# Another order of a visit in the narrow layers, half of a convolution on TensorE, one stream of sparse tiles

**Trace summary.** How to read it: one execution, slowest core, us unless ns; L and a number is a source line. 1 busy time by engine, 2 the same in 40 slices (tenths; PEclk the granted TensorE clock), 3 DMA queues, 4 the chain that set the end, 5 groups by cost and what they waited for, 6 DMA issues and landing times. The chain is left out here.

```text
span 5217.2 us, 105214 instructions
## 1 busy us (share of the span) xinstructions
PE 4335.3 (83%) x41600; PEld 3396.4 (65%) x41676; DVE 3160.3 (61%) x5361; ACT 2315.9 (44%) x4075; POOL 1096.7 (21%) x813
## 2 busy tenths in 40 slices
PE   6999999999986337999977999998697999994167
PEld 4676767676753225888845788886485888884055
DVE  4777777777735664444343667765465667666833
ACT  2454545454523112444332666664334666662033
POOL 1334344444314420000030011100321011100022
PEclk9999999999987667999988999999798999997578
DMA  2111111111100003433100111110011111112075
GB/s 65 39 44 39 45 38 46 38 45 39 47 19 16 4 12 93 112 111 110 45 28 26 42 39 38 38 40 19 11 45 41 38 39 39 38 38 97 2 285 173
DMA packets 223148, 276.87 MB, mean 53 GB/s; under 512 B 34148, under 2 KB 192619, under 8 KB 221804
## 3 DMA queue, kind: packets, MB, share of 16 engines
q1 hardware_dynamic: 215820, 251.65, 16.3%
q0 software_dynamic: 6880, 18.85, 1.7%
HBM read 250.86 MB, written 29.88 MB: 54 GB/s over the span
## 5 line engine op out<-in xcount | busy, mean ns | idle before, releaser
L534 POOL TENSOR_TENSOR b_e_sum<-b_e_sum,b_e 128x1024 f32<-128x1024 f32 (+1 forms) x176 | 422.4, 2400 | 738.6 <-ACT b_e L740 738.6
L1247 DVE TENSOR_REDUCE b_max_parts<-b_maxima 128x4 f32<-128x1024 f32 (+1 forms) x448 | 497.7, 1111 | 112.0 <-PE b_maxima L1089 101.8
L839 DVE TENSOR_TENSOR b_eL<-b_e,b_eH 128x1024 fp32r<-128x1024 f32 (+1 forms) x208 | 446.0, 2144 | 120.5 <-ACT b_eH L743 119.1
L1216 ACT ACTIVATE b_e<-b_scores 128x1024 f32<-128x1024 f32 (+1 forms) x416 | 405.1, 1021 | 149.5 <-PE b_scores L1110 149.5
L740 ACT ACTIVATE b_e<-b_pair 128x1024 f32<-128x1024 f32 (+1 forms) x208 | 212.9, 1024 | 434.0 <-PE b_pair L603 434.0
L1259 DVE TENSOR_TENSOR b_e_of_both<-b_e 128x1024 f32<-128x1024 f32 x192 | 235.2, 1225 | 279.9 <-ACT b_e L1216 279.9
L792 DVE TENSOR_REDUCE b_max_parts<-b_pair 128x1 f32<-128x1024 f32 (+1 forms) x256 | 252.1, 987 | 209.9 <-PE b_pair L577 209.9
L603 PE MATMUL b_pair<-b_qH,b_kHX 128*128 128x512 f32 (+1 forms) x832 | 346.2, 416 | 5.0 <-DVE b_qS L807 2.6
L1062 PE MATMUL b_kv<-b_cX,b_w_hi 128*128 128x256 f32 (+1 forms) x896 | 260.4, 302 | 94.5 <-ACT b_values L1202 72.2
L1106 PE MATMUL b_scores<-b_q_of_pair,b_keys 32*128 32x128 f32 x6656 | 315.2, 301 | 8.8 <-ACT b_e L1216 7.5
L180 PE MATMUL b_proj<-w_out,feat_T 128*128 128x256 f32 (+1 forms) x528 | 144.2, 421 | 189.3 <-PEq L87 189.3
(11 more groups left out here) (542 smaller groups left out, 11724.1 us busy)
## 6 DMA issues: line engine op xcount, KB each, us to landing
b_raw<-in_ctx_tiles_dram SPq DMA_DIRECT2D x192, 256.0 KB, 2.8
b_raw<-in_ctx_tiles_dram SPq DMA_DIRECT2D x208, 224.0 KB, 2.5
b_w<-in_l_experts_dram SPq DMA_DIRECT2D x64, 384.0 KB, 10.8
b_ctx_for_stats<-in_ctok_dram SPq DMA_DIRECT2D x96, 193.0 KB, 2.5
b_ctx_tok<-in_ctok_dram SPq DMA_DIRECT2D x96, 192.0 KB, 2.7
b_xT<-in_ctxT_dram SPq DMA_DIRECT2D x48, 256.0 KB
slots_x<-zero_rows SPq DMA_DIRECT2D x94, 128.0 KB, 1.8
b_x_in<-slots_x SPq DMA_DIRECT2D x94, 128.0 KB, 2.9
```

The lines of the kernel that those rows point to most:

```text
L534: nc.gpsimd.tensor_tensor(es[0:KT[n], u, :], es[0:KT[n], u, :], e[0:KT[n], s, :], ALU.add).then_inc(es_added, 1)
L839: nc.vector.tensor_tensor(eL[r, s, :], e[r, s, :], eH[r, s, :].bitcast(F32), ALU.subtract).then_inc(eL_ready, 1)
L1216: nc.scalar.activation(e[0:n, s, o, :].rearrange("p (c r n) -> p r c n", c=KD, r=PAIRS), Q[0:n, :, o, :, :], ACT.Exp).then_inc(exp_done, 1)
L1247: nc.vector.tensor_reduce(mx[:, half * 4:half * 4 + 4, (v + ahead) % VISITS], M[:, :, :].rearrange("p x (y n) -> p (x y) n", y=2)[:, :, 0: ...
```

**Timings so far.**

| what | value |
|---|---|
| time, median of 3 | 5219.63 us (5219.52 to 5234.64) |
| the profiled execution | 5219.0 us, span 5217.2 us |
| busy: PE, DVE, ACT | 4335.3, 3160.3, 2315.9 us |
| 3000 to 3250 us (narrow layer): PE, DVE, ACT busy, granted clock | 236.79, 174.44, 155.85 us of 250, 1.00 |
| first scores of the third layer's visits, last | 2887.7, 3618.8 us |
| DVE's share of a split: low part of the first rows, of the last rows | 0.41, 0.42 us |
| two exponentials of a visit (ACT) | 1.94 us |
| the convolution: first copy to first projection | 4830.29 to 4937.36 us |
| product of the S4D powers: mean of six steps (64 to 2048 elements), each of four multiplications and two sums | 0.85 us |
| between the groups of sparse tiles, PE waits for new rows | 5.02 us |

**Task.**

```python
# cross attention of layers 3 and 4: 16 heads of 16, 1601 keys per batch
q = x @ w_q + b_q; k = context @ w_k + b_k; v = context @ w_v + b_v
scores = jnp.einsum('bqhd,bkhd->bhqk', q, k) * scale
out = jnp.einsum('bhqk,bkhd->bqhd', softmax(scores), v) @ w_o + b_o
# S4D: a causal convolution of length 64, per feature
K = 2.0 * jnp.einsum('dn,dnl->dl', C, exp(dtA[:, :, None] * t)).real
y = irfft(rfft(x_t, n=2 * L) * rfft(K, n=2 * L)[None])[:, :, :L]
y = gelu(y) @ W.T + b
# two groups of 32 experts, top 2 of each, on 1024 tokens
xs = x2[tok]                                   # sorted by expert
ys = ragged_dot(silu(ragged_dot(xs, wg)) * ragged_dot(xs, wu), wd)
out = zeros.at[tok].add(ys * weight)
```

**Modification.**

- In a visit TensorE did scores, pooling, (shift), values of v+9, maxima half 0, keys of v+10, maxima half 1. It now does maxima half 0, scores, maxima half 1, keys of v+10, pooling, (shift), values of v+10.
- ACT did exponentials, values, split of v+11, keys. It now does exponentials, keys, split of v+11, values.
- DVE did the sum of the two tiles of e, maxima half 0, split of v+11, maxima half 1. It now does maxima half 0, half 1, split of v+11, then the sum.
- A maxima matmul used 128 rows, half of them zeros. It now uses the 64 rows that count, alternating between the two halves of the array and the two banks of `M`.
- The last doubling of the S4D powers makes the real part alone.
- Of the convolution, DVE does one chunk, in two accumulators and over exactly the columns that a tap reaches; TensorE does the other, by a diagonal matrix for each tap that ACT writes.
- The sparse tiles of both groups go through one stream, with 6 output buffers instead of 4, and 4 spare expert slots instead of 3.

```diff
# max_part on TensorE
-                    for j in range(4):
+                    for j in (0, 2, 1, 3):
+                        rows = slice(j // 2 * 64, (j // 2 + 1) * 64)
                         last = nc.tensor.matmul(M[:, j // 2, j % 2 * 2 * P:j % 2 * 2 * P + width],
-                                                qb[:, k % 2, (half * 4 + j) * P:(half * 4 + j + 1) * P],
-                                                kb[:, (v + ahead) % VISITS, half, 0:width], start=True, stop=True)
+                                                qb[rows, k % 2, (half * 4 + j) * P:(half * 4 + j + 1) * P],
+                                                kb[rows, (v + ahead) % VISITS, half, 0:width], start=True, stop=True)
# TensorE, a visit
                 def body(i, c, v):
+                    max_part(i, c, v, 8, 0)
                     if c >= 0:
                         scores(i, c, v)
-                        if c or v:
-                            pool_values(i, c, v, 1)
+                    max_part(i, c, v, 8, 1)
+                    project_keys(i, c, v, 10)
+                    if c >= 0 and (c or v):
+                        pool_values(i, c, v, 1)
                     if v == 6 and -1 <= c < BATCH - 1:
                         shift_rows(i, c, v)
-                    project_values(i, c, v, 9)
-                    max_part(i, c, v, 8, 0)
-                    project_keys(i, c, v, 10)
-                    max_part(i, c, v, 8, 1)
+                    project_values(i, c, v, 10)
# ScalarE, a visit, after the exponentials
-                    values_out(i, c, v, 9)
+                    keys_out(i, c, v, 10)
                     split_context(i, c, v, 11)
-                    keys_out(i, c, v, 10)
+                    values_out(i, c, v, 10)
# VectorE, a visit
                 def body(i, c, v):
+                    max_part(i, c, v, 8, 0)
+                    max_part(i, c, v, 8, 1)
+                    split_context(i, c, v, 11)
                     if v == 0 and c >= 1:
                         take_pooled(i, c - 1)
                     if v == 6 and -1 <= c < BATCH - 1:
                         shift_out(i, c, v)
                     if c >= 0:
                         add_tiles(i, c, v)
-                    max_part(i, c, v, 8, 0)
-                    split_context(i, c, v, 11)
-                    max_part(i, c, v, 8, 1)
# the convolution: TensorE and ScalarE for chunk 1
+                for s in range(SEQ):
+                    pe.wait_ge(diag_ready, s + 1)
+                    for first in (0, half):
+                        a = max(first, s)
+                        if a >= first + half:
+                            continue
+                        last = nc.tensor.matmul(y_ps[:, a:first + half, :].rearrange("p n b -> p (n b)"), diag[:, s % DIAGS, :],
+                                                xs[:, a - s:first + half - s, :].rearrange("p n b -> p (n b)"),
+                                                start=(s == 0), stop=(s == first + half - 1))
+                    last.then_inc(multiplied, 1)
...
+                    nc.scalar.activation(diag[:, s % DIAGS, :], m.ident[:, :], ACT.Copy, scale=kern[:, 1, s:s + 1]).then_inc(diag_ready, 1)
# VectorE for chunk 0
-                            nc.vector.scalar_tensor_tensor(yc, xpad[:, c, :, bass.ds(SEQ - i, reach)],
-                                                           kern[:, c, bass.ds(s, 1)], yc, ALU.mult, ALU.add).then_inc(summed, 1)
+                    dve.wait_ge(summed[s % 2], s // 2)
+                    nc.vector.scalar_tensor_tensor(part, x[:, :, 0:SEQ - s], kern[:, 0, s:s + 1], part,
+                                                   ALU.mult, ALU.add).then_inc(summed[s % 2], 1)
# the sparse tiles
-    X, Y, R, SPARE = 8, 4, 8, 3
+    X, Y, R, SPARE = 8, 6, 8, 4
-            for g in range(2):
-                for j in range(GROUP_TILES + 3):
-                    for behind, stage in stages:
-                        if 0 <= j - behind < GROUP_TILES:
-                            stage(g, j - behind)
+            for n in range(2 * GROUP_TILES + 3):
+                for behind, stage in stages:
+                    if 0 <= n - behind < 2 * GROUP_TILES:
+                        stage(*divmod(n - behind, GROUP_TILES))
```

More of the change, by code:

```diff
@@ L981, in maxima_uses @@
                     continue
+                yield from [(c, k, "m0"), (c, k, "m1")] * exists(c, k, 8)
                 yield from [(c, k, "shift")] * (k == 6 and -1 <= c < BATCH - 1)
-                yield from [(c, k, "m0"), (c, k, "m1")] * exists(c, k, 8)
         uses = Uses([x for c in range(-2, BATCH) for x in maxima_uses(c)], [], 0, [])
@@ L1154, in _ @@
                 project_keys(0, -2, 5, 9)
+                project_values(0, -2, 5, 9)
                 def body(i, c, v):
+                    max_part(i, c, v, 8, 0)
                     if c >= 0:
                         scores(i, c, v)
-                        if c or v:
-                            pool_values(i, c, v, 1)
+                    max_part(i, c, v, 8, 1)
+                    project_keys(i, c, v, 10)
+                    if c >= 0 and (c or v):
+                        pool_values(i, c, v, 1)
                     if v == 6 and -1 <= c < BATCH - 1:
                         shift_rows(i, c, v)
-                    project_values(i, c, v, 9)
-                    max_part(i, c, v, 8, 0)
-                    project_keys(i, c, v, 10)
-                    max_part(i, c, v, 8, 1)
+                    project_values(i, c, v, 10)
                 each_visit(pe, body)
@@ L1206, in _ @@
                 keys_out(0, -2, 5, 9)
+                values_out(0, -2, 5, 9)
                 def body(i, c, v):
@@ L2316, in _ @@
                 n = 1
-                while n < SEQ:
+                while 2 * n < SEQ:
                     yr, yi = (x[:, :, :].unsqueeze(2).to_broadcast([P, KD, n, N2]) for x in (zr, zi))
@@ L2321, in _ @@
                     n *= 2
-                    if n < SEQ:
-                        product(u[F], qr[F], zr[F], zi[F], zr[F], zi[F], spare)
-                        together(nc.vector.tensor_copy(zr[F], u[F]), nc.vector.tensor_copy(zi[F], qr[F]))
+                    product(u[F], qr[F], zr[F], zi[F], zr[F], zi[F], spare)
+                    together(nc.vector.tensor_copy(zr[F], u[F]), nc.vector.tensor_copy(zi[F], qr[F]))
+                yr, yi = (x[:, :, :].unsqueeze(2).to_broadcast([P, KD, n, N2]) for x in (zr, zi))
+                together(nc.vector.tensor_tensor(temps[0][:, :, :, :], Vr[:, :, 0:n, :], yr, ALU.mult),
+                         nc.vector.tensor_tensor(temps[1][:, :, :, :], Vi[:, :, 0:n, :], yi, ALU.mult))
+                together(nc.vector.tensor_tensor(Vr[:, :, n:SEQ, :], temps[0][:, :, :, :], temps[1][:, :, :, :], ALU.subtract))
                 chain.step(nc.vector.tensor_reduce(kern[:, :, :], Vr[:, :, :, :], AX.X, ALU.add))
@@ L2335, in causal_convolution_block @@
     ctx, sb, ps, sem = scope(nc, m)
+    DIAGS = 4
     with ctx:
-        xpad = sb("xpad", [P, KD, BATCH, 2 * SEQ])
-        y = sb("y", [P, KD, TOK])
-        loaded, padded, zeroed, summed, copied = (sem(x) for x in ("loaded", "padded", "zeroed", "summed", "copied"))
+        y = sb("y", [P, 2, TOK])
+        xs = sb("x_by_time", [P, SEQ, BATCH])
+        diag = sb("diagonals", [P, DIAGS, P])
+        y_ps = ps("y_ps", [P, SEQ, BATCH])
+        loaded, cleared = sem("loaded"), sem("cleared")
+        summed, joined = [sem(f"summed{k}") for k in range(2)], sem("joined")
+        by_time, diag_ready, multiplied = sem("by_time"), sem("diag_ready"), sem("multiplied")
         with engines_block(nc, m) as block:
@@ L2349, in _ @@
             def _(pool):
-                for c in range(KD):
-                    nc.gpsimd.memset(xpad[:, c, :, 0:SEQ], 0.0).then_inc(padded, 1)
-                nc.gpsimd.memset(y[:, :, :], 0.0).then_inc(zeroed, 1)
+                nc.gpsimd.memset(y[:, 1, :].rearrange("p (b n) -> p b n", b=BATCH)[:, :, 0:1], 0.0).then_inc(cleared, 1)
+            @block.tensor
+            def _(pe):
+                pe.wait_ge(by_time, 1)
+                half = SEQ // 2
+                for s in range(SEQ):
[8 more added lines that the diff above has]
+                    last.then_inc(multiplied, 1)
@@ L2354, in _ @@
             @block.scalar
             def _(act):
[L2356 to L2360, removed]
+                nc.scalar.copy(xs[:, :, :], m.xnT[:, 1, :].rearrange("p (b n) -> p n b", b=BATCH)).then_inc(by_time, 1)
@@ new lines, in _ @@
+                for s in range(SEQ):
+                    if s >= DIAGS:
+                        act.wait_ge(multiplied, s - DIAGS + 1)
+                    nc.scalar.activation(diag[:, s % DIAGS, :], m.ident[:, :], ACT.Copy, scale=kern[:, 1, s:s + 1]).then_inc(diag_ready, 1)
+                act.wait_ge(multiplied, SEQ)
+                nc.scalar.activation(m.featT[:, 1, :].rearrange("p (b n) -> p n b", b=BATCH), y_ps[:, :, :], ACT.Gelu)
```

(28 more changed lines are left out.)

**Forecast.** The prediction took the narrow layers to decide, bound by a new loop through DVE, TensorE and ACT of 7.2 us a visit against 6.5. 5219.6 + 141 - 57 = 5304 us; predicted 5300, range 5215 to 5365.

**After the run.** Change in run time: +3.4%.

The changed kernel took 5408.1 us (median of 4 runs, 5399.5 to 5416.8) against 5227.1 us (5219.5 to 5236.6) for the kernel before in the same comparison: a ratio of 1.0345, interval 1.0317 to 1.0374. It is slower by about 180 us. The profiled execution has a span of 5397.7 us against 5217.2.

The account below looks back on a forecast made before the run.

Parts of the forecast that it names:

- the loop and its price: Narrow layers: the new orders close a loop of 7.2 us against 6.5; seven visits take 51.8 us against 47.6, +121 us.
- TensorE might also lose clock, which would only add: Narrow layers: TensorE, idle for a fifth of each visit, might lose clock and add time; no size given.
- the extras of a batch: Narrow layers: DVE's pooled sums, reciprocal, outputs and all maxima now lie in the loop; counted within 51.8 us for seven visits.
- the beginning of the two layers: The first nine visits of each narrow layer were to add 20 us.
- the sum of 5304 us: Whole kernel: 5219.6 us, plus 141 for the narrow layers, minus 57 saved elsewhere.
- the later stages: Convolution, next projection, shorter last product and single sparse stream: together -57 us.
- The convolution's stage: Convolution shared by TensorE (about 57 us) and DVE (about 48): the stage falls from 107 to some 64 us, -43.
- the shorter last product: The last product, made shorter, saves 3 operations of 2.3 us, -7 us.
- the single sparse stream: Sparse tiles in one stream: saves 5 us of the refill.
- The 2 us for a projection that starts on a higher clock: The projection behind the convolution starts on a higher clock: -2 us.
- TensorE's saving by pairs: Narrow layers: pairing 64-row matmuls saves TensorE some 0.4 us a visit.
- the way to the other side: If ACT's split need not wait behind the keys, TensorE's work bounds a visit at 5.8 to 6.0 us: about 5000 us.

**Why the prediction was right on the direction and wrong on the size.**

**The main cause.** The new order of a visit makes the kernel slow. Put alone into the kernel before, it took it from 5228.3 to 5459.0 us; the whole change with only the order put back took 5159.5 us instead of 5408.1. It closes a chain through DVE: its split of the context stands ahead of the sum of e (the two tiles of exponentials), the sum ahead of the next reduction of maxima half 0, half 1 on TensorE waits for that reduction, the keys come behind half 1, and ACT splits the next piece only behind emptying and casting the keys; for that split DVE waits. Once around took 7.18 us in the trace, against about 6.5 us for the chain of before. With ACT's split moved ahead of the keys and nothing else changed, the kernel took 5234.4 us; with DVE's sum moved ahead of its split, 5282.0 us.

**Right: the loop and its price.** The prediction named this chain and put it at 7.2 us, and a batch of seven visits at 51.8 us. With TensorE's clock kept at full by redundant matmuls, a batch took 52.1 us.

**Wrong: the clock was left out of the sum.** The step that failed is "TensorE might also lose clock, which would only add", which got no term. In each batch TensorE waited once 2.1 to 2.2 us and once 2.8 us for VectorE; behind both the granted clock fell to its lower level, 1.2 GHz, for some 3.4 us, and since half 1 and keys lie in the loop, the loop grew. A batch took 54.3 us. Filling those two waits with redundant keys kept the clock at full, and took 61 us off the kernel. The prediction had both idle times in hand: the extras of a batch that it put into the loop are time in which TensorE waits. The Trainium skill, page "TensorE: Matmul & The Clock Gate", section "What's actually happening", has the array at 1.2 GHz behind idle time and at 2.4 GHz behind sustained work; the trace agrees, with 0.50 granted from 3217 to 3220 us, behind the wait of 2.23 us, and 1.00 from 3221 to 3233 us, when TensorE had worked again.

**Wrong: the beginning of the two layers was priced at 20 us in all, it cost about 38.** From ScalarE's first emptying of keys to the first scores the third layer took 64.9 us instead of 45.8. The loop without the sum goes there too, 6.0 us a visit where it had been 4.6; and while the clock is at its lower level, until about 2862 us, a visit takes 8.3 us where it had been 6.7. With the clock's 61 us these 18 us make 79 of the 104 us by which the sum of 5304 us was low; 8 us less saved in the later stages and 0.3 us more in each batch (9 us) make 96. The kernel before, too, took 5227.1 us in this comparison where the sum began with 5219.6.

**Near: the later stages, 57 us predicted, 49 seen.** The convolution's stage fell from 107.1 to 66.8 us (43 predicted, 40.3 seen), the shorter last product saved 5.0 instead of 7 us, the single sparse stream 3.7 instead of 5 (TensorE now waits 4.0 us once for an expert's weights). The 2 us for a projection that starts on a higher clock did not come: TensorE is idle for 3.9 us ahead of it, and its first four matmuls took 2.05 us as before.

**TensorE's saving by pairs came, and was worth nothing in the new order.** The prediction gave some 0.4 us of TensorE's time a visit; a half of the maxima went from 0.61 to 0.39 us, 0.44 us for both. The Trainium skill, page "TensorEngine Tiling (Array Packing)", section "Available Configurations", lists two tiles for 64 rows and 128 columns; the trace agrees, with 168.9 us busy for 1792 matmuls of 64 rows against 255.4 for as many of 128, at 0.27 us each in both. It saved time only in the old order of a visit, where a batch went from 47.4 to 46.6 us; in the new one a batch took 54.35 us without the pairs and 54.29 with them.

**Wrong: the way to the other side.** The prediction gave about 5000 us, 5.8 to 6.0 us a visit, for the case that ACT's split need not wait behind the keys. With ACT's split moved ahead of the keys the kernel took 5234.4 us. The prediction left out the chain exponentials, split, keys out, values, maxima, scores: an ordinary visit took 6.55 us there. It also left out about 2 us a batch in which DVE waited for GpSimd, below, and a clock that fell in some batches.

**What to carry to other kernels.**

When the calls of a visit are put in another order on engines that run in order, go once around every chain that comes back to its own start one visit later, through all engines, and add up the durations; a wait that the order removes can be cheaper than the chain that it closes, and here the order alone cost 231 us. The other parts of this change, with the old order kept, took the kernel from 5228.3 to 5159.5 us. Put short work that has no waiting reader (a sum needed one visit later) ahead of an instruction that waits for another engine: here 126 us. Hand over what another engine needs as early as it can be: ACT's split ahead of the keys gave 174 us. The two together were not run. If a chain leaves TensorE idle for some 2 us again and again, look at the granted clock behind it and give it a term in the sum, here 61 us.

**What the runs showed of the hardware that I had not expected.**

- More matmuls made the kernel faster: redundant keys in two visits of each batch (once in one, twice in the other) kept the granted clock at 1.00 and took the kernel from 5408.1 to 5346.9 us.
- A two-input instruction of DVE waited for one of GpSimd's. With ACT's split ahead of the keys, GpSimd's masked queries ran from 3130.61 to 3133.00 us, and DVE's first split instruction, started at 3130.75, ended at 3133.15: 2.40 us, where the same shape took 0.29 us in the kernel with the new order alone. With DVE's sum ahead of its split it took 1.93 us in the same place. The Trainium skill, page "SBUF — State Buffer", section "SBUF: two separate sides", tells of one pair of ports that the two share under an exclusive lock, held for a whole instruction by the one that starts first; the trace agrees, as DVE ended 0.15 us behind GpSimd. In the next visit TensorE waited 1.86 us for DVE. A batch took 47.7 us at full clock for the 46.3 expected; that these 2.1 us are the reason was not tested by a run. The kernel before had such a meeting too: there the split took 1.16 us, and GpSimd's instruction, begun 0.14 us behind DVE's sum, 3.31 us instead of the 2.38 of the changed kernel.
- The length of a wait alone does not tell whether TensorE's clock falls behind it. In the kernel with ACT's split ahead of the keys the same wait of 1.86 us stood in each batch of seven visits: behind the one that ended at 3423.06 us the clock stayed at 1.00 and the batch took 47.7 us, around the one that ended at 3470.78 us it fell to 0.50 for some 7 us and the batch took 50.7 us. In the kernel with the new order alone it fell behind most waits of 2.1 us, but not behind the one that ended at 3172.69 us. What decides it is open.
